# A graph network's first attention layer: projections in one written-out block, relation products as pairs of 64-row tiles, tables by node

## The chip, the core and the metric

The kernel runs on one core of a Trainium2 chip. The core has five engines that work side by side, each with a queue of its own: PE (matrix products into PSUM), DVE and ACT (vector work; both read PSUM), POOL (here it issues the gathers) and SP (here it issues the other DMAs). They wait for each other through semaphores. The metric is the device time of one execution in microseconds (us).

## What is computed

Four graph layers run one after the other on 3125 nodes of 256 features with 50,000 edges; after each comes `x = layernorm(x + layer(x))`. Layer 0 passes messages with an edge gate, layer 1 is the attention with typed nodes that this change is about, layer 2 a graph attention with 8 heads, layer 3 a sum per relation. Layer 1, cut to what matters:

```
k, q, v = typed_matmul(x, k_linears | q_linears | v_linears, node_type)   # 4 node types, 256 x 256 each
q_att = einsum('nhd,rhde->rnhe', q, relation_att)     # 8 relations, 4 heads of 64
v_msg = einsum('nhd,rhde->rnhe', v, relation_msg)
score = sum(q_att[etype, col] * k[row], -1) * relation_pri[etype] / sqrt(64)
alpha = softmax of score over the edges that share a col
agg   = segment_sum(alpha * v_msg[etype, row], col)
out   = sigmoid(skip)[node_type] * typed_matmul(agg, a_linears, node_type)
```

The kernel moves `relation_att` over to the keys: for each node and relation a table row holds the transformed key (256) and the transformed value (256). An edge then gathers one row by relation and source node.

## The kernel before

Nodes are padded to 25 tiles of 128 (NT = 25, P = 128), the edges, sorted by destination, to 416 chunks of 128 (NCH). The program is a row of blocks; all engines meet between two blocks. Around the change they are: the end of layer 0, the preparing block of layer 1, its projection pass, its attention (`Attend1`), and later layers.

**The preparing block** (lines 1883 to 1942). SP loads the query, key and value weights (`wq`, `wk`, `wv`, 12 loads), `pri`, the node types (`types_i`, broadcast to all partitions) and the 64 x 64 relation weights, which go onto the diagonals of zeroed 128 x 128 blocks `w_att` and `w_msg`. PE transposes `w_att` (line 1906), DVE scales it (line 1913). In the same block `Segments` makes masks that mark where a destination's run of edges begins and ends: PE transposes the keys of all edges, DVE compares neighbours, SP stores the masks (line 1223) twelve times, four rows apart for the pass with 4 heads and eight for the pass with 8, and brings the ends of the chunks back (lines 1226 to 1228); DVE then makes `seams`, `whole` and `through` (lines 1204 to 1210). DVE's own order sets the cast of the node types (line 1921) behind these.

**The projection pass** (lines 1944 to 1977) works on the 25 tiles in five lanes that are offset against each other, with one PSUM bank a lane. `Steps` and `node_pass` hold a list of steps per tile and put each engine's part in order, as a loop. A tile's steps: ACT copies the tile of x (line 1954), PE transposes it (line 759), DVE makes four copies of it, each masked to one node type (line 1858), PE multiplies them by `wq` (line 1869); ACT and DVE split the queries into three bf16 parts (lines 1960 to 1963); PE multiplies by `wk` and `wv` (line 1970), ACT copies the result as `kv_t` (line 1974). Then eight relation products follow (line 1835), each 128 x 512 with 128 rows, of which two heads of 64 fill the diagonal blocks and the rest is zero. Each is copied out by ACT or DVE in turn (line 1842) into `stage`, and SP stores 1 MB for the keys' and 1 MB for the values' half of the table (line 1849). The table's rows are ordered by relation, then node.

float32 products stand in the trace as two instructions each.

Of the kernel before, what the change touches and what calls it, by code (L numbers as in the profile page):

```python
# [144 lines left out]
class Build:  # L145


    def __init__(self, nc, ins, out, ctx):
        self.nc, self.ins, self.out, self.ctx = nc, ins, out, ctx
        sb = self.sb  # L150
        self.ticks, self.node_steps = self.sem("ticks"), None
# [21 lines left out]
    def sem(self, name):  # L173
        return self.ctx.enter_context(self.nc.semaphore(name))

# [91 lines left out]
def sort_edges(b, r, load_more):  # L267
# [6 lines left out]
    with ExitStack() as own, nc.Block() as block:  # L274
# [61 lines left out]
        def _(e):  # L336
# [72 lines left out]
            step(e.tensor_scalar(fb[:, :], raw["edge_type_8"][:, :], float(NP), None, ALU.mult))  # L409
# [7 lines left out]
            step(e.tensor_tensor(r.rec[:, :, R_REL], fb[:, :], raw["src"][:, :], ALU.add))  # L417
# [28 lines left out]
class Ranking:  # L446


    def __init__(self, b, r):
# [4 lines left out]
        self.high, self.low, self.looked, self.moved = sem("high"), sem("low"), sem("looked"), sem("moved")  # L454
        self.ranked, self.multiplied, self.chosen = sem("ranked"), sem("multiplied"), sem("chosen")
# [346 lines left out]
class Messages:  # L802
# [7 lines left out]
    def __init__(self, b, own, acc, table, parts, w, slot_rows):  # L810
# [11 lines left out]
        self.hot_t_made, self.fetched, self.joined, self.active = sem("hot_t_made"), sem("fetched"), sem("joined"), sem("active")  # L822
        self.dotted, self.scaled, self.turned, self.kinds = sem("dotted"), sem("scaled"), sem("turned"), sem("kinds")
# [312 lines left out]
class Segments:  # L1136


    def __init__(self, b, ctx, slot_rows):
# [3 lines left out]
        self.masks = {h: b.dram(f"masks{h}", [NCH * h, 4 * P], BF16) for h in (H1, H2)}  # L1143
# [11 lines left out]
    def tensor(self, e, b):  # L1155

        for bank, word in ((4, R_KEY), (5, R_DST)):
# [11 lines left out]
    def open_tables(self, b, own):  # L1169

        sb = lambda n, s, d=F32: b.sb(n, s, d, own)
        self.key, self.same = sb("seg_key", [CP, CG, P]), sb("seg_same", [CP, 3, CG, P])
# [3 lines left out]

    def vector(self, e, b):

        kept, n = self.kept, [0]
        key, segs, same = self.key, self.segs, self.same  # L1180

        def step(last, wait=True):
            n[0] += 1
            last.then_inc(kept, 1)
            if wait:
                e.wait_ge(kept, n[0])

        def finish(out, hit):
            return e.tensor_scalar(out, hit, -1.0, BIG, ALU.add, ALU.mult)
# [3 lines left out]
        e.tensor_copy(self.local_0[:, :], b.ps[0:CP, 5, 0:CG * P:P])  # L1193
        step(e.tensor_copy(key[:, :, :], b.ps[0:CP, 4, :].rearrange("c (g q) -> c g q", g=CG)))
        e.tensor_tensor(same[:, 0, :, 1:P], key[:, :, 1:P], key[:, :, 0:P - 1], ALU.is_equal)
        e.tensor_tensor(same[:, 1, :, :], key[:, :, :], key[:, :, 0:1].to_broadcast([CP, CG, P]), ALU.is_equal)
        step(e.tensor_tensor(same[:, 2, :, :], key[:, :, :], key[:, :, P - 1:P].to_broadcast([CP, CG, P]), ALU.is_equal))
        finish(segs[:, :, 0, 1:P], same[:, 0, :, 1:P])
        finish(segs[:, :, 1, 0:P - 1], same[:, 0, :, 1:P])
        finish(segs[:, :, 2, :], same[:, 1, :, :])  # L1200
        step(finish(segs[:, :, 3, :], same[:, 2, :, :]), wait=False)

        e.wait_ge(self.back, 16 * 3)
# [3 lines left out]
        step(e.tensor_copy(self.opens[:, :], self.local_f[:, 0:NCH:WIN]))  # L1207
        finish(self.seams[:, :], self.seams[:, :])
        step(finish(self.whole[:, :], self.whole[:, :]))
        step(e.tensor_tensor(self.through[:, :], self.seams[:, :], self.whole[:, :], ALU.add))  # L1210

    def sync(self, e):
# [6 lines left out]
        n = 3  # L1219
# [1089 lines left out]
```

## Time and profile before

| | us |
|---|---|
| median of 3 runs | 4438.19 (4436.42 to 4439.93) |
| profiled execution, its own time | 4438.67 |
| its span | 4436.9 |
| preparing block of layer 1, from its first load to the pass | 1456.9 to 1511.0 |
| projection pass | 1511.0 to 1980.6 |
| attention of layer 1 | from 1980.6 |

Over the whole span PE is busy 74%, DVE 61%, POOL 46%, ACT 43%, at a mean granted clock of 0.853. These shares mix stages with different limits, so the stages are read apart. A timeline row gives start, length, engine, line and operation; `x16` means that 16 instructions in a row are merged, and the bracket gives the idle time before it and what ended it. A recorded matmul is longer than the distance to the next one, as its end lies behind its last column.

### The profile page before, as it was taken

The page shows a single profiled execution, that of the slowest core. Times are in us where ns is not written, and L with a number is a line of the kernel's source. Part 1 is how long each engine was busy: PE and PEld are TensorE (multiplying, and loading weights), DVE is VectorE, ACT ScalarE, POOL GpSimd, SP SyncE. Part 2 cuts the span into 40 slices and gives each one's busy share as a digit, 9 for nine tenths or more (in the row PEclk, how much of TensorE's full clock was granted, in tenths as well). Part 3 has the DMA queues.
Part 4 walks back from the last instruction along what each step waited for, and adds up shares of the span by engine and source line. Part 5 has one row for each costly group of instructions (what it writes and reads, how often), then busy time and mean ns, then how long its engine had stood idle before and what let it go on. Part 6 is the DMA issues. An engine that isn't in the chain of part 4 may idle for free. (4 is left out here: it accounts for less than half of the span.)

```text
span 4436.9 us, 63807 instructions
## 1 busy us (share of the span) xinstructions
PE 3266.8 (74%) x16322; PEld 2098.1 (47%) x16322; DVE 2726.4 (61%) x7959; ACT 1895.2 (43%) x5899; POOL 2048.0 (46%) x2072
## 2 busy tenths in 40 slices
PE   1116109999888499976888887858888889788874
PEld 1114005555566377754555554646666655333331
DVE  9993019999733222227888884448888875444444
ACT  0002005555555122214777773127777766433332
POOL 1777767777500000015555550046665610277773
PEclk9999559999988699987888888979999989865665
DMA  4331027777600333356666661056666633333333
GB/s 137 106 102 37 29 60 235 239 237 238 170 0 0 99 114 113 113 183 208 188 187 184 188 172 47 31 183 195 194 193 193 196 86 133 134 104 102 103 103 81
DMA packets 294420, 601.10 MB, mean 135 GB/s; under 512 B 62358, under 2 KB 163370, under 8 KB 293226
## 3 DMA queue, kind: packets, MB, share of 16 engines
q0 software_dynamic: 132464, 386.82, 31.0%
q1 hardware_dynamic: 161657, 210.77, 14.4%
q8 instruction: 129, 2.11, 0.2%
q14 instruction: 170, 1.38, 0.1%
HBM read 486.99 MB, written 110.44 MB: 135 GB/s over the span
## 5 line engine op out<-in xcount | busy, mean ns | idle before, releaser
L1315 POOL DMA_INDIRECT a_rows<-table,met x568 | 547.0, 963 | 1150.6 <-POOLq L626 798.2
L2184 POOL DMA_INDIRECT rows_in<-table,met x416 | 411.5, 989 | 390.2 <-SPq L2238 263.7
L2207 PE MATMUL ps<-rows_in,hot_w 128*128 128x256 f32 x832 | 442.2, 642 | 111.0 <-ACT hot_w L2196 53.7
L587 POOL DMA_INDIRECT records<-rec,rows x391 | 412.4, 1055 | 213.5 <-issue 118.5
L831 POOL DMA_INDIRECT rows_in<-table,met x416 | 412.9, 993 | 141.6 <-issue 78.3
L2207 PEld LDWEIGHTS ps<-rows_in,hot_w 128*128 128x128 f32 x832 | 194.9, 287 | 358.4 <-ACT hot_w L2196 181.6
L2235 DVE TENSOR_TENSOR acc<-acc,ps 128x256 f32 x416 | 175.3, 421 | 303.1 <-PE ps L2207 296.4
L1785 PE MATMUL ps<-a_rows,a_hot 128*128 128x260 f32 x1136 | 327.1, 415 | 18.9 <-DVE acc L1791 10.6
L1791 DVE TENSOR_TENSOR acc<-acc,ps 128x520 f32 x416 | 287.6, 691 | 71.9 <-PE ps L1785 52.6
L1315 POOL DMA_INDIRECT xs<-table,met x264 | 253.8, 961 | 166.4 <-PE ps L1701 56.8
L2196 ACT ACTIVATE hot_w<-hot,met 128x128 f32<-128x128 f32 x416 | 166.6, 401 | 381.7 <-PE ps L2207 333.2
L1842 DVE COPY stage<-ps 128x512 f32<-128x512 f32 x150 | 102.7, 688 | 329.2 <-PE ps L1835 328.7
L850 ACT ACTIVATE z<-z 128x512 f32<-128x512 f32 x208 | 131.2, 631 | 394.9 <-DVE z L958 394.9
L1522 ACT CAST a_hot<-ps 128x512 f32<-128x512 bf16 x208 | 121.8, 585 | 391.9 <-PE ps L1553 391.8
L1780 ACT ACTIVATE a_rows<-a_rows 128x64 f32<-128x64 f32 x1136 | 281.4, 336 | 0.6
L1697 ACT ACTIVATE a_rows<-a_rows 128x64 f32<-128x64 f32 x1136 | 281.3, 336 | 0.6
L1701 PE MATMUL ps<-a_rows,a_hot 128*128 128x260 f32 x568 | 225.8, 492 | 33.6 <-DVE acc L1704 23.7
L915 PE MATMUL ps<-rows_in,hot_w 128*128 128x272 f32 x832 | 244.5, 417 | 3.4 <-ACT hot_w L865 3.4
L891 PE MATMUL ps<-by_dst,hot_t 128*128 x1248 | 212.0, 279 | 41.6 <-issue 39.4
L1664 PE MATMUL ps<-q_parts,a_hot_t 128*128 x1248 | 204.3, 302 | 44.4 <-DVE a_hot_t L1392 27.1
L1785 PEld LDWEIGHTS ps<-a_rows,a_hot 128*128 128x128 f32 x1136 | 200.3, 196 | 67.9 <-ACT a_rows L1780 34.3
L944 DVE TENSOR_TENSOR acc<-acc,ps 128x272 f32 x416 | 180.8, 435 | 47.2 <-DVE acc L944 43.6
(385 smaller groups left out, 7079.8 us busy)
## 6 DMA issues: line engine op xcount, KB each, us to landing
table<-stage SPq DMA_DIRECT2D x75, 1024.0 KB, 4.4
a_dst_row<-slot_rows SPq DMA_DIRECT2D x104, 256.0 KB, 3.7
dst_row<-slot_rows SPq DMA_DIRECT2D x52, 256.0 KB
rows_in<-table,met POOLq DMA_INDIRECT x832, 3.5
by_dst<-lo_rows SPq DMA_DIRECT2D x24, 512.0 KB, 4.2
by_dst<-dst_rows SPq DMA_DIRECT2D x24, 512.0 KB, 5.0
a_rows<-table,met POOLq DMA_INDIRECT x568, 3.8
table<-stage SPq DMA_DIRECT2D x25, 260.0 KB, 2.0
```

Source lines behind the costliest of these rows:

```text
L587: e.indirect_dma_start(b.meta, bass.IndirectOffsetOnAxis(ap=r.rows[:, c:c + 1], axis=0), r.rec[:, c, :], None).then_inc(s, 16)
L831: e.indirect_dma_start(self.rows[:, n % self.RING, 0:2 * D], None, self.table, bass.IndirectOffsetOnAxis(ap=self.b.met[:, n, R_SRC:R_SRC + ...
L891: e.matmul(out, self.hot_t[:, half, k, :], row[:, m * D:(m + 1) * D], start=(m == 0), stop=False)
L915: e.matmul(b.ps[:, 4 + n % 4, 0:D + ET], self.hot_w[:, n % self.AHEAD, :], self.rows[:, n % self.RING, D:2 * D + ET], start=True, stop=Tru ...
L1315: e.indirect_dma_start(self.row(n, 0, self.width), None, self.table, bass.IndirectOffsetOnAxis(ap=b.met[:, n, self.word:self.word + 1], ax ...
L1697: last = e.mul(value, value, row[:, 2 * D + h:2 * D + h + 1])
L1701: return e.matmul(self.b.ps[:, 2 + n % 2, 0:D + H1], hot, self.row(n, D, 2 * D + H1), start=True, stop=True)
L1780: last = e.mul(value, value, row[:, h:h + 1])
L1785: last = e.matmul(self.b.ps[:, 2 + 2 * (n % 2) + g, 0:GW2], hot, self.group(n, g), start=True, stop=True)
L1791: return e.tensor_tensor(both, both, self.b.ps[:, at:at + G2, 0:GW2], ALU.add)
L2184: e.indirect_dma_start(self.rows[:, n % self.RING, :], None, self.table, bass.IndirectOffsetOnAxis(ap=self.b.met[:, n, R_REL:R_REL + 1], a ...
L2207: e.matmul(b.ps[:, n % self.BANKS, 0:D], self.hot_w[:, n % GRP_H, :], self.rows[:, n % self.RING, :], start=True, stop=True).then_inc(self ...
```

## The change

- The preparing block and the pass become one block, the class `Projections`, with every engine's instructions for the 25 tiles written out. PE's order per tile: transpose of the next tile, queries of this tile, relation products of the tile before, keys and values of this tile. Transposes read x directly.
- Relation weights are held as 64 rows, without zeroed blocks. The products of two heads form a pair: two products over rows 0 to 63 and 64 to 127, each 128 x 512 over 8 relations, into two banks. ACT copies the even heads, DVE the odd ones. Two pairs of banks are used in turn.
- `stage` has three slots of a whole tile (keys and values), stored by one DMA of 2 MB, contiguous per node: the table's rows are ordered by node, then relation. The same order is used for layer 3's table, and the index word R_REL is made to match.
- The node types are loaded first. The masks are stored once, and each head's copy is made when a window loads them. The chunks' ends are used by DVE after tile 8.
- Several passes share semaphores by name (`shared`).

```diff
-            step(e.tensor_scalar(fb[:, :], raw["edge_type_8"][:, :], float(NP), None, ALU.mult))
+            step(e.tensor_scalar(fb[:, :], raw["src"][:, :], float(NR), None, ALU.mult))
...
-            step(e.tensor_tensor(r.rec[:, :, R_REL], fb[:, :], raw["src"][:, :], ALU.add))
+            step(e.tensor_tensor(r.rec[:, :, R_REL], fb[:, :], raw["edge_type_8"][:, :], ALU.add))
...
-        for h, dram in self.masks.items():
-            rows = dram.rearrange("(g p h) f -> h p g f", g=CG, h=h)
-            for k in range(h):
-                e.dma_start(rows[k], flat).then_inc(self.stored, 16)
-                n += 1
-        e.wait_ge(self.stored, 16 * n)
+        e.dma_start(self.masks.rearrange("(g p) f -> p g f", g=CG), flat).then_inc(self.stored, 16)
+        e.wait_ge(self.stored, 16 * 4)
...
-                        seg.masks[H][r0:r0 + WIN * H, :]).then_inc(self.mask_in[w % 2], 16)
+                        seg.masks[w * WIN:(w + 1) * WIN, :].unsqueeze(1).to_broadcast([WIN, H, 4 * P])).then_inc(self.mask_in[w % 2], 16)
...
-        rows = table.rearrange("(r n) f -> n r f", r=NR)
+        rows = table.rearrange("(n r) f -> n r f", r=NR)
...
+class Projections:
+    SLOTS = 3
+    X, Q, KV, PAIRS = 0, 1, 2, ((3, 4), (5, 6))
...
+    def sync(self, e):
...
+        load_all(e, self.types_in, [(self.types_i[:, :], on_all(ins["node_type_4"]))])
+        load_all(e, self.wq_in, [(self.wq[:, ty, :, :], typed("L1_gnn_q_linears", ty)) for ty in range(NTY)])
...
+        self.seg.sync(e)
+        for t in range(NT):
+            e.wait_ge(self.even_kept, self.e0 + 4 * (t + 1))
+            e.wait_ge(self.odd_kept, self.o0 + 4 * (t + 1))
+            e.dma_start(self.table[t * P * NR:(t + 1) * P * NR, :].rearrange("(p r) f -> p (r f)", r=NR),
+                        self.stage[:, t % self.SLOTS, :, :].rearrange("p r f -> p (r f)")).then_inc(b.stored[t % TL], 16)
+        b.wait_stores(e)
...
+        def relate(t, pair):
+            m, o = pair // 2, pair % 2
+            past = 4 * t + pair - 1
+            if past > 0:
+                e.wait_ge(self.even_kept, self.e0 + past)
+                e.wait_ge(self.odd_kept, self.o0 + past)
+            weights = (self.w_att, self.w_msg)[m]
+            for odd in range(2):
+                rows = slice(odd * DK, (odd + 1) * DK)
+                last = e.matmul(ps[:, self.PAIRS[pair % 2][odd], :], self.kv_t[rows, t % 2, m, o, :],
+                                weights[rows, o, :, :].rearrange("p r f -> p (r f)"), start=True, stop=True)
+            last.then_inc(self.related, 1)
...
+        self.seg.tensor(e, b)
+        turn_x(0)
+        for t in range(NT + 1):
+            if t + 1 < NT:
+                turn_x(t + 1)
+            if t < NT:
+                queries(t)
+            if t == 1:
+                e.wait_ge(self.att_made, 4)
+            if t:
+                e.wait_ge(self.kv_kept, self.k0 + t)
+                for pair in range(4):
+                    relate(t - 1, pair)
+            if t < NT:
+                project(t)
+            if t == 0:
+                turn_att()
...
-                with nc.Block() as block:
-                    @block.gpsimd
-                    def _(e):
-                        e.memset(w_att[:, :, :, :], 0.0).then_inc(zeroed, 1)
-                        e.memset(w_msg[:, :, :, :], 0.0).then_inc(zeroed, 1)
...
-            relation_tables(b, steps, lambda at, o: kv_t[:, at.lane, 0, o, :], w_att, stage, stored, table[:, 0:D], (was, 32))
-            relation_tables(b, steps, lambda at, o: kv_t[:, at.lane, 1, o, :], w_msg, stage, stored, table[:, D:2 * D], (was + 16, 32))
-            node_pass(b, steps, after={"sync": b.wait_stores})
+            Projections(b, own, seg, types, q_parts, table).launch()
```

PE in the projection pass before, around one tile: `L1835` are relation products of tiles in different lanes, `L759` the transposes, `L1869` the queries, `L1970` keys and values.

```order
L1835 MATMUL ps<-w_att,kv_t 128x512 x2
L759 MATMUL ps<-ident,kv_t 128x128 x2
L1835 MATMUL ps<-w_att,kv_t 128x512 x2
L1869 MATMUL ps<-wq,x_ty 128x256 x8
L1970 MATMUL ps<-x_ty,wk 128x128 x16
L1970 MATMUL ps<-x_ty,wv 128x128 x16
L1835 MATMUL ps<-w_msg,kv_t 128x512
```

PE in the changed block, tile 0 and the first half of tile 1: `L1968` are the transposes, `L1980` the queries, `L1995` keys and values, `L2004` the attention weights' transposes, `L2017` the 64-row relation products.

```order
L1980 MATMUL ps<-wq,x_ty 128x256 x8
L1995 MATMUL ps<-x_ty,wk 128x128 x16
L1995 MATMUL ps<-x_ty,wv 128x128 x16
L2004 MATMUL ps<-ident,stage 128x128 x16
L1968 MATMUL ps<-ident,xs 128x128 x2
L1980 MATMUL ps<-wq,x_ty 128x256 x8
L2017 MATMUL ps<-w_att,kv_t 128x512 x4
L2017 MATMUL ps<-w_msg,kv_t 128x512 x4
L1995 MATMUL ps<-x_ty,wk 128x128 x16
```

The relation products of a tile now stand in one run behind the next tile's queries, where they were spread among the steps of other lanes, and the attention weights are transposed behind tile 0's keys and values, where a block of its own did it.

SP in the preparing block before, with the first store of the pass behind it:

```order
L215 DMA wq<-in_L_gnn_q_linears 128x2x256 x4
L215 DMA wk<-in_L_gnn_k_linears 128x2x256 x4
L215 DMA wv<-in_L_gnn_v_linears 128x2x256 x4
L215 DMA pri<-in_L_gnn_relation_pri 128x32
L215 DMA types_i<-in_node_type 128x3125
L215 DMA w_att<-in_L_gnn_relation_att 64x8x64 x4
L215 DMA w_msg<-in_L_gnn_relation_msg 64x8x64 x4
L1218 DMA chunk_ends<-seg_key 104x4x1 x2
L1218 DMA chunk_ends<-seg_local 104x4x1
L1223 DMA masks<-segs 104x4x512 x12
L1226 DMA seg_first<-chunk_ends 8x416
```

SP in the changed block:

```order
L221 DMA stage<-in_node_type 128x3125
L221 DMA wq<-in_L_gnn_q_linears 128x2x256 x4
L221 DMA wk<-in_L_gnn_k_linears 128x2x256 x4
L221 DMA wv<-in_L_gnn_v_linears 128x2x256 x4
L221 DMA pri<-in_L_gnn_relation_pri 128x32
L221 DMA stage<-in_L_gnn_relation_att 64x8x64 x4
L221 DMA w_msg<-in_L_gnn_relation_msg 64x8x64 x4
L1228 DMA chunk_ends<-seg_key 104x4x1 x2
L1228 DMA chunk_ends<-seg_local 104x4x1
L1229 DMA masks<-segs 104x4x512
L1231 DMA seg_first<-chunk_ends 8x416
```

The node types moved from the fifth place to the first (into a free slot of `stage`), and the mask stores shrank from twelve to one.

## Rows read from the trace of the kernel before

**Rows 1.** Stretches: length, each engine's busy time (instructions), granted clock, DMA share, GB/s.

```profile
1456.90:1511.00 54.10, 5.57 (x24) 4.79 (x24) 10.40 (x24) 0.00 (x1) 3.70 (x3) 0.50 0.75 203
1540.00:1955.00 415.00, 415.00 (x2318) 315.04 (x2317) 106.15 (x227) 90.02 (x185) 0.00 (x0) 1.00 0.34 113
1980.60:2700.00 719.40, 557.26 (x2760) 345.58 (x2760) 576.15 (x1515) 479.23 (x1844) 395.07 (x416) 0.83 0.64 187
```

The engines in these rows are, in order, PE, PE's weight loads, DVE, ACT and POOL.

**Rows 2.** Timeline of PE over one tile of the projection pass.

```profile
1793.72 1.02 PE L1835 MATMUL ps<-w_att,kv_t 128*128 128x512 f32 x2
1794.58 1.88 PE L1835 MATMUL ps<-w_msg,kv_t 128*128 128x512 f32 x4
...
1800.81 3.62 PE L1869 MATMUL ps<-wq,x_ty 128*128 128x256 f32 x16
1804.27 3.73 PE L1970 MATMUL ps<-x_ty,wk 128*128 128x128 f32 x32
1807.84 3.74 PE L1970 MATMUL ps<-x_ty,wv 128*128 128x128 f32 x32
1811.41 0.59 PE L1835 MATMUL ps<-w_msg,kv_t 128*128 128x512 f32 x1
```

**Rows 3.** Timeline of SP in the preparing block.

```profile
1456.92 1.94 SPq L215 DMA_DIRECT2D wq<-in_L_gnn_q_linears  x4
...
1464.32 0.43 SPq L215 DMA_DIRECT2D types_i<-in_node_type  x1
...
1477.62 17.32 SPq L1223 DMA_DIRECT2D masks<-segs  x12
```

**Rows 4.** Timeline of PE and DVE from the loads to the first queries.

```profile
1478.94 3.65 PE L1906 MATMUL ps<-ident,w_att 128*128 128x128 f32 x16 [20.06 <-DMA w_msg<-in_L_gnn_relation_msg]
...
1505.86 1.79 DVE L1921 CAST types<-types_i 128x3125 bf16<-128x3125 int32 x1
...
1513.65 6.37 PE L1869 MATMUL ps<-wq,x_ty 128*128 128x256 f32 x16 [1.50 <-DVE x_ty L1858]
```

**Rows 5.** Timeline at the end of the pass and the next block's first DMA.

```profile
1968.15 1.13 PE L1835 MATMUL ps<-w_msg,kv_t 128*128 128x512 f32 x2 [3.18 <-ACT stage L1842]
1969.31 0.69 DVE L1842 COPY stage<-ps 128x512 f32<-128x512 f32 x1 [3.62 <-PE ps L1835]
1970.06 0.50 PEld L1835 LDWEIGHTS ps<-w_msg,kv_t 128*128 128x128 f32 x2 [1.61 <-DVE stage L1842]
...
1980.59 0.34 SPq L1321 DMA_DIRECT2D a_kept_rows<-xs  x1
```

**Rows 6.** Groups in the stretch 1540 to 1955: busy, mean ns | idle before, releaser.

```profile
L1842 DVE COPY stage<-ps 128x512 f32<-128x512 f32 x93 | 63.4, 687 | 275.9 <-PE ps L1835 275.4
L1858 DVE SCALAR_TENSOR_TENSOR x_ty<-types,ps 128x256 f32<-128x256 f32 (+1 forms) x88 | 30.9, 412 | 10.2 <-PE ps L759 10.2
L1842 ACT COPY stage<-ps 128x512 f32<-128x512 f32 x93 | 54.4, 585 | 91.1 <-PE ps L1835 60.3 <-DMA table<-stage 30.7
```

**Rows 7.** Timeline of PE in layer 0: products over 128, 16, 128 rows.

```profile
1374.13 0.71 PE L1085 MATMUL ps<-sn_t,msg 128*128 128x128 f32 x4 [0.20 <-ACT t_t L1078]
1374.78 0.48 PE L1086 MATMUL ps<-t_t,r 16*128 16x128 f32 x2
1375.19 0.71 PE L1085 MATMUL ps<-sn_t,msg 128*128 128x128 f32 x4
```

**Rows 8.** DMA issues: size of each, median us from issue to landing.

```profile
table<-stage SPq DMA_DIRECT2D x75, 1024.0 KB, 4.4
...
table<-stage SPq DMA_DIRECT2D x25, 260.0 KB, 2.0
...
types_i<-in_node_type SPq DMA_DIRECT2D x1, 1562.5 KB, 9.0
```

**Rows 9.** Groups of gathers on POOL, layer 0 (by node) and layer 3 (by relation).

```profile
L831 POOL DMA_INDIRECT rows_in<-table,met x416 | 412.9, 993 | 141.6 <-issue 78.3 <-PE ps L915 49.5 <-POOLq L626 13.7
L2184 POOL DMA_INDIRECT rows_in<-table,met x416 | 411.5, 989 | 390.2 <-SPq L2238 263.7 <-issue 121.0 <-PE ps L2207 5.5
```

More of the change, by code:

```diff
@@ L1142, in __init__ @@
         self.opens = sb("opens", [H2, NW])
[L1143 removed]
+        self.masks = b.dram("masks", [NCH, 4 * P], BF16)
         self.dst_rows = slot_rows.dst
@@ L1155, in tensor @@
     def tensor(self, e, b):
-        for bank, word in ((4, R_KEY), (5, R_DST)):
+        for bank, word in ((self.KEY, R_KEY), (self.LOCAL, R_DST)):
             for g in range(CG):
@@ L1175, in open_tables, with finish @@
         self.first, self.last, self.local_f = (sb(f"seg_{k}", [H2, NCH]) for k in ("first", "last", "open"))
+    def finish(self, e, out, hit):
+        return e.tensor_scalar(out, hit, -1.0, BIG, ALU.add, ALU.mult)
     def vector(self, e, b):
[L1179 to L1189, printed above, removed]
+        kept, key, segs, same, finish = self.kept, self.key, self.segs, self.same, self.finish
         e.wait_ge(self.turned, 1)
@@ L1948, in layer1 @@
-            early.close()
-            stage = sbo("stage2", [P, TL, NR, D])
-            x_ty, kv_t = sbo("x_ty", [P, TL, NTY, KD, P]), sbo("kv_t", [P, TL, 2, KD, P])
-            xt = kv_t[:, :, 0, :, :].rearrange("p l k n -> p l (k n)")
-            steps, stored, was = Steps(b, "pre1", TL, skewed=True), b.stored, b.stores
-            b.stores += 32 * (NT // TL)
-            steps.add("scalar", lambda e, at: e.copy(xt[:, at.lane, :], b.tile(b.xs, at.item)), apart=True)
-            turn_tile(b, steps, lambda at: xt[:, at.lane, :], None, None)
@@ L1956, in layer1 @@
-            typed_steps(b, steps, types, x_ty)
-            steps.add("tensor", lambda e, at: typed_rows(e, b, at, (0, D), x_ty, wq))
-            q_rest = kv_t[:, :, 1, :, :].rearrange("p l k n -> p l (k n)")
-            q_part = lambda at, k: b.tile(q_parts, at.item)[:, k * D:(k + 1) * D]
-            steps.add("scalar", lambda e, at: e.copy(q_part(at, 0), b.ps[:, at.lane, 0:D]), apart=True)
-            steps.add("vector", lambda e, at: e.tensor_tensor(q_rest[:, at.lane, :], b.ps[:, at.lane, 0:D], q_part(at, 0), ALU.subtract), apart=True)
@@ L1962, in layer1 @@
-            steps.add("scalar", lambda e, at: e.copy(q_part(at, 1), q_rest[:, at.lane, :]), apart=True)
-            steps.add("vector", lambda e, at: e.tensor_tensor(q_part(at, 2), q_rest[:, at.lane, :], q_part(at, 1), ALU.subtract), apart=True)
-            def turned(e, at):
-                for m, wt in enumerate((wk, wv)):
-                    for o in range(KD):
-                        out = b.ps[:, at.lane, (m * KD + o) * P:(m * KD + o + 1) * P]
-                        for n, (ty, k) in enumerate((ty, k) for ty in range(NTY) for k in range(KD)):
-                            last = e.matmul(out, wt[:, ty, k, o * P:(o + 1) * P], x_ty[:, at.lane, ty, k, :],
-                                            start=(n == 0), stop=(n == NTY * KD - 1))
-                return last
```

273 lines of the change are left out of this document (200 added, 73 removed).

## The prediction

> **What bounds the kernel now.** I read the stretches first, then one tile of the pass, then the block ahead of it, then the ends. In [rows 1] the reader is to see two very different stretches. From 1540 to 1955 us, the middle of the projection pass, PE is busy 415.00 of 415.00 us at a granted clock of 1.00 (the upper of its two levels, 2.4 GHz), and DVE and ACT are busy about a quarter of the time or less. Nothing but PE's own work sets the pace there. From 1456.9 to 1511, the preparing block, PE has 5.57 us of work in 54.1 us.
>
> [Rows 2] is one tile on PE, and the differences of its starts price each step. From 1793.72 to 1800.81 stand eight relation products and two transposes: 7.09 us. Two instructions (one float32 product) take 1794.58 - 1793.72 = 0.86 us, so one instruction takes 0.43, sixteen take 6.88, and the transposes 0.21. The queries take 1804.27 - 1800.81 = 3.46 us, keys and values 3.57 each, 7.14 together. The tile's period is 1811.41 - 1793.72 = 17.69 us, and 25 of them are 442 us. The pass lasts from 1511.0 to 1980.6 (the next block's first DMA [rows 5]), 469.6 us, so 27 us go into filling and emptying it.
>
> In the preparing block, SP issues the loads in a row, then twelve stores of the same masks, 17.32 us of issuing alone [rows 3]. Only behind these do the ends come back, and DVE, which waits for them, casts the node types at 1505.86 [rows 4]. The first query product starts at 1513.65 [rows 4], 56.7 us after the block's first load at 1456.92 [rows 3].
>
> **The start.** One block replaces two, and the node types are loaded first. They took 9.0 us to land [rows 8], so they are there at 1466; the segment masks' first part on DVE is done by then. Cast 1.79 us [rows 4] and four maskings of 0.41 [rows 6] lead to 1469.5. The first queries come after a stretch at a clock of 0.50 [rows 1], the low level (1.2 GHz), and take 6.4 us as the first ones do now [rows 4]: 1476. All loads had landed by 1478.9, when the attention weights' transposes began [rows 4]; issued nearly in the same order, key and value weights are there by 1477 at the latest. Their product takes 7.1 to 10 us by the clock, taken as 7.5; the sixteen transposes take 1.8 us at the full clock (3.65 at the low one [rows 4]). So tile 1's queries start at about **1487** (bounds 1480, if the loads are faster alone, and 1497, if the clock stays low through both). DVE's eight scalings of 64 rows lie under tile 1's queries. The twelve stores become one, and the ends of the chunks are used only after tile 8; these are off the path. The POOL memset is short and SP's wait for it is over before SP gets there.
>
> **The period.** Queries 3.46, keys and values 7.14 and transposes 0.21 stay: 10.8 us. The relation products become four pairs, each of two products over 64 rows, rows 0 to 63 and rows 64 to 127, into two banks. The trace has no two small products side by side. Its nearest rows give the ends. The low one: a pair has the 128 rows by 512 columns of one full product, 0.86 us [rows 2]. The high one: the two go one after the other, and a 16-row product is no cheaper than a 128-row one (both spend 0.11 an instruction in [rows 7], once the changes of size are taken off): 1.72. I take the low end, since the full product is the nearest row: it shows all 128 rows working at once, and the two halves share no row and no bank. The page TensorEngine Tiling (Array Packing), Key Properties, of the Trainium skill says that tiles work independently and in parallel; by that a pair would cost the same 0.86 us.
>
> Both products come as two instructions each, so the odd one starts when the even one is at its second half. Pairs then follow every 0.86 us, or every 1.08 if the next weights load only when the instruction ahead has started, as loads do now; I take the middle. A change of tile size costs too: in [rows 7] four 128-row instructions take 0.65 us to the next start where 0.45 is their own time (3.57/32 = 0.112 each [rows 2]), and two 16-row ones 0.41 where it is 0.22. That is 0.2 us a change, two changes per tile. The same page says there that a change of the tiling mode drains the engine, and these rows agree with 0.2 us.
>
> Then the copies. ACT takes the even banks (0.585 us), DVE the odd ones (0.687) [rows 6]; each pair has two banks and there are two such sets. So pair 3 waits for the copies of pair 1. From [rows 5], a matmul recorded as ending at 1969.28 (0.16 past its last column) lets DVE start at 1969.31, and PE's next weight load starts 0.06 after the copy. With 0.11 for that load the gap from a pair's last column to the pair after next is 0.19 + 0.69 + 0.06 + 0.11 = 1.05 us. Stepping through: pair 1's last column is at 1.29, pair 3 starts at 2.34 instead of 1.72, pair 4 follows at 3.20 and ends at 4.49; with the longer spacing, 4.9. I take 4.7, plus 0.4 for the two changes. The tiling page, PSUM Bottleneck, of the Trainium skill warns that tiling speeds up TensorE but not the copies out of PSUM. In this count the copies cost 0.6 us of a tile; without them the period would be 15.3. **Period: 10.8 + 4.7 + 0.4 = 15.9 us** (15.3 to 16.8 with copies in runs of 64 columns a third slower). DVE needs 4 copies, 4 maskings and two steps of a masking's size, 5.2 us of it; ACT less.
>
> **The end.** The last 24 periods end at 1487 + 381.6 = 1868.6. The last tile's relations and copies add 5.6. Its store is now 2 MB: 260 KB land in 2.0 us and 1024 KB in 4.4 [rows 8], so 2048 KB in about 7.6, and with the block's change 8: **1882** against 1980.6, a gain of 98 us.
>
> **The rest.** The tables by node move the rows that the gathers fetch. The stage behind the pass has DVE busy 576 and POOL 395 of 719 us [rows 1]; a gather there stays covered. In the last layer POOL issues 416 gathers back to back. By rows of a table by node a gather took 993 ns, by rows of a table by relation 989 [rows 9]: 2 us at most, taken as nothing. Masks read four or eight times from one row move the same bytes to the chip. Writing 25 tiles out instead of looping adds no instruction to the tile. Nothing else is touched.
>
> **The rivals.** (1) *The halves don't overlap.* A pair takes 1.72, the copies are covered, the period is 10.8 + 6.9 + 0.4 = 18.1, longer than now. 1487 + 24 x 18.1 + 7.9 + 8 = 1937, so only the start's gain is left, minus the switches: 4395 us. For it: no row shows an overlap, and the change's products have no other in the kernel. Against: separate rows and banks. (2) *Slower.* Every 64-row instruction pays what a change of size pays, since its position changes all the time: 16 x (0.43 + 0.2) = 10.1, period 21.1. That ends at 1487 + 506 + 11.2 + 8 = 2012, 32 us late: 4471 us. It decides from a period of 19.8 us on, which is relations and changes over 9.0 us. For it are [rows 7]; against it, the size stays the same within the four pairs. (3) *The clock falls* in the pass, as in the stretch behind, where PE is busy 557 of 719 us at 0.83 [rows 1]. PE would wait some 0.6 of 15.9 us here, far less; a mean of 0.95 would add 5% of 382, 19 us: 4360. This lies in the range.
>
> **How the numbers follow.** The profiled execution took 4438.67 us, its span 4436.9; the median of the runs is 4438.19, 0.5 less, which I neglect. 4438.7 - 98 = **4340 us**. Chances: the forecast with (3) as its slow end 0.77, rival (1) 0.14, rival (2) 0.06, no change for a mixture of these 0.03. The forecast's own bounds: a period 0.6 shorter gives 14 us, an early start 7, so 4322 with some of both; the slow side is 4366. To hold 8 in 10 the range takes in rival (1) with a few us: 4322 to 4400. A measurement of this kernel tells about 0.2% (9 us) from no change. Faster 0.91: the forecast and rival (1). Slower 0.06, same 0.03.
>
> **What would show it.** In the profile after: the first queries near 1470, tile 1's near 1487; starts of queries 15.9 us apart; within a tile the even and odd product of a pair overlapping, four pairs in under 5 us, and a wait of PE for a copy ahead of the third pair. Relation instructions 0.43 us apart in single file would show rival (1); 0.6 apart, rival (2). The attention stage behind should last as long as before. The forecast is wrong if that stage or the last layer moves by more than 5 us, or if the period is outside 15.3 to 16.8.

## The result, and the profile after

The changed kernel takes **4314.25 us** (median; 4309.02 to 4317.91), the kernel before beside it 4439.33 us (4434.36 to 4447.48): a ratio of 0.9715 (95% interval 0.9705 to 0.9726), 125 us less. The forecast was 4340 us with a range from 4322 to 4400. The sign and the mechanism came as forecast; the gain was larger, and the time lies 8 us below the range.

The profiled execution took 4322.47 us with a span of 4320.5. The 8 us above the median lie outside the pass: single executions differ by some us in all that stands ahead of it and behind it. So the runs below are compared by one stretch as well, **the pass**: from the first load of its block to the first DMA of the next block. It repeats within 0.3 us: 399.35 us here and 399.56 in a second run of the same kernel (e_again), whose profiled execution took 4315.64 us. Before it was 1980.59 - 1456.92 = 523.67 [rows 3, 5], so 124.3 of the 125 us are there.

The stretches, with the columns of [rows 1]:

```profile
1460.20:1486.30 26.10, 17.24 (x110) 15.65 (x111) 9.09 (x22) 1.36 (x3) 1.81 (x1) 0.73 1.04 230
1502.30:1846.00 343.70, 341.64 (x2242) 268.37 (x2241) 114.03 (x233) 81.08 (x161) 0.00 (x0) 1.00 0.34 141
1859.60:2577.10 717.50, 560.39 (x2760) 348.04 (x2760) 576.96 (x1514) 475.83 (x1838) 395.07 (x416) 0.83 0.64 187
```

The preparing stretch is down from 54 us to 26. The two don't end at the same event: the 54 us end ahead of the first tile's queries, the 26 already hold the first tile's queries, keys and values, and the second tile's queries follow without a break. In the middle of the pass PE is still busy without a gap that counts, 341.64 of 343.70 us, at a granted clock of 1.00. The attention stage behind lasts 717.5 us where it lasted 715.6.

One tile on PE, answering to [rows 2]:

```profile
1712.44 3.62 PE L1980 MATMUL ps<-wq,x_ty 128*128 128x256 f32 x16
1715.99 1.99 PE L2017 MATMUL ps<-w_att,kv_t 64*128 64x512 f32 x8
1718.07 1.99 PE L2017 MATMUL ps<-w_msg,kv_t 64*128 64x512 f32 x8
1719.99 3.84 PE L1995 MATMUL ps<-x_ty,wk 128*128 128x128 f32 x32
1723.67 3.74 PE L1995 MATMUL ps<-x_ty,wv 128*128 128x128 f32 x32
...
1727.46 3.62 PE L1980 MATMUL ps<-wq,x_ty 128*128 128x256 f32 x16
```

The period is 1727.46 - 1712.44 = **15.02 us**, where 15.9 was forecast and 17.69 stood before. From the first relation product to the first key product it is 4.00 us; eight products took 6.88 before.

How the pairs run is seen in PE's weight loads of the same tile. Each row gives the start, the length and the count of loads that follow one another or lie upon one another:

```profile
1715.99 0.30 PEld L2017 LDWEIGHTS ps<-w_att,kv_t 64*128 64x128 f32 x4 [0.33 <-issue]
1716.53 0.19 PEld L2017 LDWEIGHTS ps<-w_att,kv_t 64*128 64x128 f32 x2 [0.24 <-issue]
1716.95 0.19 PEld L2017 LDWEIGHTS ps<-w_att,kv_t 64*128 64x128 f32 x2 [0.23 <-issue]
1718.04 0.33 PEld L2017 LDWEIGHTS ps<-w_msg,kv_t 64*128 64x128 f32 x4 [0.89 <-ACT stage L2102]
```

One load takes 186 ns (median), and two end within 0.19 us: they lie side by side. The even and the odd product start together, and their second instructions start together too; such couples follow each other every 0.43 us. The last row is the third pair's wait for the copies of the first.

The start, answering to [rows 3] (SP) and [rows 4] (PE, DVE):

```profile
1460.29 0.35 SPq L221 DMA_DIRECT2D stage<-in_node_type  x1
...
1480.76 0.61 SPq L1229 DMA_DIRECT2D masks<-segs  x1
1491.92 0.27 SPq L1231 DMA_DIRECT2D seg_first<-chunk_ends  x1
```

```profile
1471.12 5.23 PE L1980 MATMUL ps<-wq,x_ty 128*128 128x256 f32 x16
1477.12 3.84 PE L1995 MATMUL ps<-x_ty,wk 128*128 128x128 f32 x32 [0.78 <-DMA wv<-in_L_gnn_v_linears]
...
1484.37 1.91 PE L2004 MATMUL ps<-ident,stage 128*128 128x128 f32 x16
1486.12 0.38 PE L1968 MATMUL ps<-ident,xs 128*128 128x128 f32 x2
1486.34 3.62 PE L1980 MATMUL ps<-wq,x_ty 128*128 128x256 f32 x16
```

The first queries stand 10.8 us behind the block's first load (56.7 before), tile 1's 26.05 us. The end, answering to [rows 5]:

```profile
1852.10 0.69 DVE L2088 COPY stage<-ps 128x512 f32<-128x512 f32 x1 [0.17 <-PE ps L2017]
1859.64 0.32 SPq L1326 DMA_DIRECT2D a_kept_rows<-xs  x1
```

The DMA landings, answering to [rows 8], and the gathers of layer 0 and layer 3, answering to [rows 9]:

```profile
table<-stage SPq DMA_DIRECT2D x25, 2048.0 KB, 6.3
...
table<-stage SPq DMA_DIRECT2D x25, 1024.0 KB, 3.8
...
stage<-in_node_type SPq DMA_DIRECT2D x1, 1562.5 KB, 7.0
```

```profile
L2344 POOL DMA_INDIRECT rows_in<-table,met x416 | 411.7, 990 | 388.8 <-SPq L2398 262.3
...
L839 POOL DMA_INDIRECT rows_in<-table,met x416 | 414.0, 995 | 141.0 <-issue 78.6
```

A gather costs what it cost (995 and 990 ns against 993 and 989). The copies of 128 x 512 cost what they cost as well: 692 ns on DVE and 586 on ACT, in runs of 64 columns, against 687 and 585 [rows 6]; the prediction's slow bound (a third dearer) had no ground.

### The profile page after: what moved, and what is told of

It is laid out like the page before. It is cut to its first block and busy times, and to the rows that moved or that the text cites. A ratio compares the mean times of both kernels' runs of the same rounds, so it can differ in the third digit from the quotient of the medians.

```text
span 4320.5 us, 63282 instructions
## 1 busy us (share of the span) xinstructions
PE 3208.0 (74%) x16322; PEld 2068.1 (48%) x16322; DVE 2734.8 (63%) x7964; ACT 1886.7 (44%) x5874; POOL 2047.8 (47%) x2070
## 5 line engine op out<-in xcount | busy, mean ns | idle before, releaser
L2367 PE MATMUL ps<-rows_in,hot_w 128*128 128x256 f32 x832 | 453.2, 657 | 99.8 <-ACT hot_w L2356 48.3
L1789 PE MATMUL ps<-a_rows,a_hot 128*128 128x260 f32 x1136 | 336.7, 425 | 18.4 <-DVE acc L1795 10.4
L1705 PE MATMUL ps<-a_rows,a_hot 128*128 128x260 f32 x568 | 229.2, 500 | 32.1 <-DVE acc L1708 23.0
L1708 DVE TENSOR_TENSOR acc<-acc,ps 128x260 f32 x416 | 174.1, 418 | 46.9 <-PE ps L1705 37.1
```

What stands on the lines that cost most here:

```text
L1705: return e.matmul(self.b.ps[:, 2 + n % 2, 0:D + H1], hot, self.row(n, D, 2 * D + H1), start=True, stop=True)
L1789: last = e.matmul(self.b.ps[:, 2 + 2 * (n % 2) + g, 0:GW2], hot, self.group(n, g), start=True, stop=True)
L2367: e.matmul(b.ps[:, n % self.BANKS, 0:D], self.hot_w[:, n % GRP_H, :], self.rows[:, n % self.RING, :], start=True, stop=True).then_inc(self ...
```

## The experiments

My theory after the result: the pass gains 66 us from pairs that run side by side, about 40 from a start that no longer waits for the ends of the chunks, and the table's order is worth nothing. Within the period there would be four pairs (3.43 us), two changes of tile size (0.4) and the third pair's wait for a copy. The expectations took that period from the second full tile of the trace (1502.35 to 1517.30), 14.95 us with 0.30 of waiting; in the steady pass it is 15.02, with 0.37. Rivals stand in the expectations. The last two columns are read from the traces.

| run | median, us | ratio to before (95%) | pass, us | period, us |
|---|---|---|---|---|
| the changed kernel | 4314.25 | 0.9715 (0.9705 to 0.9726) | 399.35 | 15.02 |
| e_full_rows | 4378.55 | 0.9865 (0.9847 to 0.9883) | 465.91 | 17.69 |
| e_one_half (odd heads left out) | 4391.10 | 0.9894 (0.9876 to 0.9912) | 475.29 | 18.08 |
| e_before_masks_once | 4419.62 | 0.9956 (0.9939 to 0.9973) | 509.83 | as before |
| e_twelve_ends_first | 4354.12 | 0.9803 (0.9781 to 0.9824) | 440.98 | 15.02 |
| e_three_sets | 4309.34 | 0.9706 (0.9693 to 0.9720) | 389.80 | 14.65 |
| e_split_relations | 4314.19 | 0.9720 (0.9705 to 0.9736) | 399.49 | 15.05 |
| e_even_odd_by_two | 4348.16 | 0.9799 (0.9784 to 0.9815) | 435.88 | 16.48 |
| e_even_even_odd_odd | 4349.43 | 0.9800 (0.9785 to 0.9815) | 436.35 | 16.50 |
| e_again (changed kernel) | 4317.61 | 0.9725 (0.9712 to 0.9738) | 399.56 | 15.02 |
| e_relation_major | 4320.74 | 0.9728 (0.9714 to 0.9741) | 400.27 | 15.02 |
| e_masks_twelve | 4317.42 | 0.9723 (0.9710 to 0.9736) | 399.75 | 15.02 |
| e_three_sets_halves | 4305.72 | 0.9698 (0.9684 to 0.9711) | 389.61 | 14.65 |

**e_full_rows**: the pairs alone undone. Not shown are the zeroing of the wider weights and the room that is made for them.

```diff
-        self.w_att, self.w_msg = (sb(n, [P, KD, NR, DK]) for n in ("w_att", "w_msg"))
+        self.w_att, self.w_msg = (sb(n, [P, KD, NR, P]) for n in ("w_att", "w_msg"))
...
-                last = e.matmul(ps[:, self.PAIRS[pair % 2][odd], :], self.kv_t[rows, t % 2, m, o, :],
-                                weights[rows, o, :, :].rearrange("p r f -> p (r f)"), start=True, stop=True)
+                last = e.matmul(ps[:, self.PAIRS[pair % 2][odd], :], self.kv_t[:, t % 2, m, o, :],
+                                weights[:, o, odd * 4:(odd + 1) * 4, :].rearrange("p r f -> p (r f)"), start=True, stop=True)
```

> The changed kernel with the pairs alone undone: eight relation products of 128 rows by 512 columns per tile, as before, over weights that are zero off the diagonal; the rest of the change stays. My theory, the pairs run side by side and are the whole of the shorter period: PE's tile goes back to 3.46 + 7.14 + 0.21 + 16 x 0.43 = 17.7 us (changed kernel: 14.95 from one queries start to the next), without any change of tile size; 24 periods of 2.75 us more, 66 us, so 4380 us, 0.987 of the kernel before; the start of the pass stays within 3 us (one more memset on POOL). Rival, the period is shorter because the pass is written out: the period stays near 15 us and the time near 4314.

PE over one tile:

```profile
1501.51 3.62 PE L1984 MATMUL ps<-wq,x_ty 128*128 128x256 f32 x16
1504.97 3.60 PE L2020 MATMUL ps<-w_att,kv_t 128*128 128x512 f32 x8
1508.40 3.60 PE L2020 MATMUL ps<-w_msg,kv_t 128*128 128x512 f32 x8
1511.83 3.73 PE L1999 MATMUL ps<-x_ty,wk 128*128 128x128 f32 x32
...
1519.20 3.62 PE L1984 MATMUL ps<-wq,x_ty 128*128 128x256 f32 x16
```

4378.55 us against 4380 expected; the period is 17.69 us again and the pass 66.6 us longer than the changed kernel's. The written-out pass alone does not shorten the period; the pairs do. The products go back to 6.86 us, with no time lost at their ends.

**e_one_half**: both products of a pair on rows 0 to 63; this kernel leaves out the odd heads' part of the tables.

```diff
-                rows = slice(odd * DK, (odd + 1) * DK)
+                rows = slice(0, DK)
```

> The changed kernel, but both products of a pair read rows 0 to 63 of the weights and of the keys or values, so the odd heads' part of the tables isn't computed (the even heads' stands in its place). Same instruction count, same shapes, same banks; only the rows differ. My theory, two products run side by side because they stand on different row halves: here they go one after the other, 1.72 us a pair, the period is 10.8 + 6.9 + 0.4 = 18.1 us, and the time 4314 + 24 x 3.15 = 4390 us, 0.989 of the kernel before. Rival, a product over 64 rows is simply half as dear as one over 128: the period stays at 15 us and the time at 4314.

PE over one tile:

```profile
1701.84 3.62 PE L1980 MATMUL ps<-wq,x_ty 128*128 128x256 f32 x16
1705.39 3.70 PE L2017 MATMUL ps<-w_att,kv_t 64*128 64x512 f32 x8
1708.93 3.59 PE L2017 MATMUL ps<-w_msg,kv_t 64*128 64x512 f32 x8
1712.45 3.84 PE L1995 MATMUL ps<-x_ty,wk 128*128 128x128 f32 x32
...
1719.92 2.32 PE L1980 MATMUL ps<-wq,x_ty 128*128 128x256 f32 x10
```

The period is 18.08 us (18.1 expected). Sixteen instructions of 64 rows go in single file at the 0.43 us of a 128-row one: half the rows save nothing by themselves. This is rival (1) of the prediction, made to happen. It also prices the change of tile size alone: 1712.45 - 1705.39 = 7.06 us where sixteen times 0.429 is 6.86, and 0.1 more on either side (3.55 from the queries' start against 3.46, 3.67 for the keys' products against 3.57): 0.4 us a tile, two changes of 0.2.

**e_even_odd_by_two** and **e_even_even_odd_odd**: two pairs behind one wait, the second run in another order.

```diff
-            past = 4 * t + pair - 1
+            past = 4 * t + pair
...
-            for odd in range(2):
+            for odd, o in ((0, 0), (1, 0), (0, 1), (1, 1)):
...
-            last.then_inc(self.related, 1)
+            last.then_inc(self.related, 2)
```

and in the second run

```diff
-            for odd, o in ((0, 0), (1, 0), (0, 1), (1, 1)):
+            for odd, o in ((0, 0), (0, 1), (1, 0), (1, 1)):
```

> The changed kernel with the pairs issued two at a time behind one wait (both sets of banks free), and one release for both, in the order even, odd, even, odd; the partner of the next run. Two pairs take 1.72 us, the next two wait for both copies of DVE: 0.19 + 2 x 0.69 + 0.06 + 0.11 = 1.74 us between the groups where 0.30 is lost now. Period 14.95 + 1.44 = 16.4, 24 x 1.44 = 35 us more: 4349, 0.980.

> As the run before it, but the four products of two pairs in the order even, even, odd, odd. If PE takes products in the order of the program and only then runs neighbours on different row halves side by side, the second even product waits for the first, the first odd one runs beside the second even one and the second odd one alone: 2.58 us for two pairs, not 1.72, and the period 1.72 us longer, 18.1 us: 4390, 0.989. If each row half takes its own next product whatever stands between them in the program, two pairs take 1.72 us and the time is that of the run before, 4349. If only single instructions can overlap at the joint, 3.0 us for two pairs, period 19.0, 4411.

PE in the first of them, and in the second:

```profile
1715.12 1.99 PE L2017 MATMUL ps<-w_att,kv_t 64*128 64x512 f32 x8
1718.66 1.99 PE L2017 MATMUL ps<-w_msg,kv_t 64*128 64x512 f32 x8 [1.55 <-ACT stage L2102]
```

```profile
1704.57 1.99 PE L2017 MATMUL ps<-w_att,kv_t 64*128 64x512 f32 x8
1708.12 1.99 PE L2017 MATMUL ps<-w_msg,kv_t 64*128 64x512 f32 x8 [1.56 <-ACT stage L2102]
```

Both orders take 1.99 us for two pairs (1.72, 0.1 for the change of tile size, and 0.16 by which the last record's end lies behind its last column), and the times are the same: 4348.16 and 4349.43, 4349 expected. That PE takes products in the order of the program falls: it would have given 2.58 us or 3.0. A row half goes on with its own next product, though two products of the other half stand ahead of it in the program.

**e_three_sets**: a third set of banks.

```diff
+    SETS = ((3, 4), (5, 6), (7, 0), (3, 4))
...
-            past = 4 * t + pair - 1
+            past = {0: 4 * t, 3: 4 * t + 1}.get(pair, 0)
...
+            if pair == 2:
+                e.wait_ge(self.masked, self.m0 + min(t + 3, NT))
...
+            if t >= 3:
+                e.wait_ge(self.odd_kept, self.o0 + 4 * (t - 3) + 3)
```

> The changed kernel with a third set of two PSUM banks for the pairs (bank 7, and bank 0, which the maskings have read by then), so that a tile's third pair writes banks that nothing has to be copied out of first. My theory: of the 3.93 us from a tile's first relation product to its first key product, four pairs are 3.43 and half of the changes of tile size 0.2 (both as in the run with one row half), so 0.30 us is the third pair's wait for the first pair's copies. It goes: period 14.95 - 0.30 = 14.65 us, 25 times 0.3 is 7.5 us less than the changed kernel, 4307, 0.970 of the kernel before. Rival: the 0.30 us belong to the pairs themselves (the second weights of a row half load late), and stay: 4314, 0.9715.

PE over one tile:

```profile
1700.82 3.62 PE L1983 MATMUL ps<-wq,x_ty 128*128 128x256 f32 x16
1704.37 1.99 PE L2022 MATMUL ps<-w_att,kv_t 64*128 64x512 f32 x8
1706.19 1.88 PE L2022 MATMUL ps<-w_msg,kv_t 64*128 64x512 f32 x8
1708.00 3.84 PE L1998 MATMUL ps<-x_ty,wk 128*128 128x128 f32 x32
...
1715.47 3.62 PE L1983 MATMUL ps<-wq,x_ty 128*128 128x256 f32 x16
```

The period is 14.65 us, as expected: the third pair follows the first by 1.82 us and not 2.08, and the keys' products come 3.63 us behind the first relation product and not 4.00. So the wait is worth 0.37 us a tile. The pass is 9.6 us shorter, 25 times that and a little, since the first full tile loses more to this wait. In the time, 0.9706 lies below 0.9715 and 0.9725, but the intervals overlap; the trace settles it, the time alone does not.

**e_split_relations**: two pairs, the keys, two pairs, the values.

```diff
-                for pair in range(4):
-                    relate(t - 1, pair)
-            if t < NT:
-                project(t)
+                relate(t - 1, 0)
+                relate(t - 1, 1)
+            if t < NT:
+                project(t, 0)
+            if t:
+                relate(t - 1, 2)
+                relate(t - 1, 3)
+            if t < NT:
+                project(t, 1)
```

> The changed kernel with another order within a tile: two pairs, the keys' products, two pairs, the values' products. The third pair then never waits for a copy, but there are four changes of tile size a tile and not two. My theory, 0.2 us a change, 0.30 us for the wait: period 14.95 - 0.30 + 0.40 = 15.05 us, 2.5 us more than the changed kernel, 4317, 0.972. Rival, a change costs nothing where the next product's weights load ahead: period 14.65, 4307, 0.970.

PE over one tile:

```profile
1704.33 1.99 PE L2020 MATMUL ps<-w_msg,kv_t 64*128 64x512 f32 x8
...
1719.38 1.99 PE L2020 MATMUL ps<-w_msg,kv_t 64*128 64x512 f32 x8
```

The period is 1719.38 - 1704.33 = 15.05 us: the wait of 0.37 is gone and two changes of 0.2 have come. The time is the changed kernel's (pass 399.49): the two cost the same, and the few hundredths of a tile come back in the first one, in which the wait was longest.

**e_before_masks_once**: the kernel before, with the masks stored once.

```diff
-        for h, dram in self.masks.items():
-            rows = dram.rearrange("(g p h) f -> h p g f", g=CG, h=h)
-            for k in range(h):
-                e.dma_start(rows[k], flat).then_inc(self.stored, 16)
-                n += 1
-        e.wait_ge(self.stored, 16 * n)
+        e.dma_start(self.masks.rearrange("(g p) f -> p g f", g=CG), flat).then_inc(self.stored, 16)
+        e.wait_ge(self.stored, 16 * 4)
```

> The kernel before with one edit: the masks are stored once, and the loads in the attention stage repeat the row per head. Before, SP's wait for its fifteen stores is over at 1501.6, 6.6 us after the last issue; in the changed kernel, with four stores, it is over 10.5 us after the last issue. So here about 1478.2 + 10.5 = 1488.7: 13 us earlier, and all that follows with it, since DVE casts the node types only behind the ends: 4426 us (4421 to 4434), 0.997. Rival, the eleven stores are hidden behind the three stores of the ends, which are issued ahead of them: no difference, 4439.

Timeline of SP and DVE in its preparing block:

```profile
1480.58 0.57 SPq L1219 DMA_DIRECT2D masks<-segs  x1
1490.55 0.27 SPq L1221 DMA_DIRECT2D seg_first<-chunk_ends  x1
...
1494.82 1.79 DVE L1915 CAST types<-types_i 128x3125 bf16<-128x3125 int32 x1
```

The pass is 13.84 us shorter (13 expected). The time is 17.8 us shorter: 4419.62 lies a little below the 4421 to 4434 that were expected, but its interval takes in the pass's gain. The eleven stores were on the path, but cost less than the 16 us that they took to issue, since SP's wait for the four stores that are left is over only 10 us after their issue.

**e_twelve_ends_first**: the changed kernel with the start of before.

```diff
+        for h, dram in self.masks.items():
+            rows = dram.rearrange("(g p h) f -> h p g f", g=CG, h=h)
...
         e.wait_ge(self.seg.kept, 4)
+        self.seg.vector_ends(e)
         masks(0)
...
-            if t == 8:
-                self.seg.vector_ends(e)
```

> The changed kernel with the start of before put back: twelve stores of masks, and DVE works on the ends of the chunks ahead of the first maskings and not after tile 8. My theory: the last store is issued at about 1498.5, the wait is over 6.6 us later, the ends are loaded and worked on by 1509, the first queries start at 1511 instead of 1471, and tile 1's at 1527 instead of 1486: 40 us more, 4354 us, 0.981 of the kernel before. Rival, the pass waits for its weights in any case (key and value weights, attention weights), and the order of DVE's work is worth less than 10 us: under 4325.

DVE ahead of the first maskings:

```profile
1464.29 1.73 DVE L2078 CAST types<-stage 128x3125 bf16<-128x3125 int32 x1
1505.27 0.06 DVE L1211 MEMSET seams<- 8x1 bf16 x1 [39.26 <-DMA seg_open<-chunk_ends]
```

The time is 4354.12 (4354 expected), the pass 41.6 us longer. DVE waits 39 us for the ends with the node types long cast.

**e_masks_twelve**: the twelve stores alone, the order of the start as changed.

```diff
-        self.masks = b.dram("masks", [NCH, 4 * P], BF16)
+        self.masks = {h: b.dram(f"masks{h}", [NCH * h, 4 * P], BF16) for h in (H1, H2)}
```

> The changed kernel with the twelve stores of masks and their loads without repetition put back, the rest of its start as it is. In the kernel before, storing once moved the first queries by 13.9 us; here my theory is that the stores lie beside PE's first tiles, since nothing waits for the ends before tile 9: 4314 us, within 5 of the changed kernel, first queries 10.8 us after the block's first load as there. Rival, the stores of the masks hold SP back from the first tables' stores and the third buffer fills: PE's first tiles wait, 10 us or more: over 4324.

No difference: 0.9723 beside 0.9725, pass 399.75. The first table's store goes out some 12 us later, and nothing waits for it. Of the edits at the start it is the order (ends used after tile 8) that pays; storing once pays only where something waits for the stores.

**e_again** and **e_relation_major**: the changed kernel, and the same with tables by relation.

```diff
-            step(e.tensor_scalar(fb[:, :], raw["src"][:, :], float(NR), None, ALU.mult))
+            step(e.tensor_scalar(fb[:, :], raw["edge_type_8"][:, :], float(NP), None, ALU.mult))
...
-            step(e.tensor_tensor(r.rec[:, :, R_REL], fb[:, :], raw["edge_type_8"][:, :], ALU.add))
+            step(e.tensor_tensor(r.rec[:, :, R_REL], fb[:, :], raw["src"][:, :], ALU.add))
...
-            e.dma_start(self.table[t * P * NR:(t + 1) * P * NR, :].rearrange("(p r) f -> p (r f)", r=NR),
-                        self.stage[:, t % self.SLOTS, :, :].rearrange("p r f -> p (r f)"))
+            e.dma_start(self.table.rearrange("(r n) f -> n r f", r=NR)[t * P:(t + 1) * P, :, :],
+                        self.stage[:, t % self.SLOTS, :, :])
```

> The changed kernel itself, as the partner of the next two on the same chip: 4314 us, 0.9715 of the kernel before, the period 14.95 us.

> The changed kernel with both tables by relation again: the record's row is the edge's type times the nodes plus the node, and a tile's store goes out as 1024 pieces of 2 KB and not as 128 of 16 KB. My theory, as in the prediction, the order of the table's rows is worth nothing: the gathers stay near 990 ns, the stores lie beside PE's work, only the last store of the pass lands some 1 to 2 us later: 4315 us (4309 to 4322). Rival, rows by node lie together for edges of one source and save the gathers or the stores something that the pass or the last layer feels: 10 us or more slower than the changed kernel, over 4324.

0.9728 beside 0.9725, pass 0.7 us longer. A store of 2 MB in pieces of 2 KB lands in 6.9 us and not 6.3, and only the last one of the pass is felt. The order of the rows is worth nothing that this kernel can show.

**e_three_sets_halves**: the third set, and the last store in two halves.

```diff
+        for m, sem in enumerate((self.keys_out, b.stored[t % TL])):
+            e.wait_ge(self.even_kept, self.e0 + 4 * t + 2 * (m + 1))
+            e.wait_ge(self.odd_kept, self.o0 + 4 * t + 2 * (m + 1))
+            e.dma_start(rows[:, :, m * D:(m + 1) * D], self.stage[:, t % self.SLOTS, :, m * D:(m + 1) * D]).then_inc(sem, 16)
```

> The changed kernel with the third set of banks (as in that run), and the last tile's store in two halves, keys first, so that the second half is 1 MB and not 2. In the changed kernel the next block's first DMA follows the last copy's end by 6.85 us, with a landing of 6.3; 1 MB of the other tables lands in 3.8. My theory: the period is 14.65 us (7.5 us in all) and that gap 4.4 (2.5 us): 10 us less than the changed kernel, 4304 to 4307, 0.970 of the kernel before. Rival, the halves' rows of 1 KB land so much slower than whole rows of 16 KB that the second ends no earlier, or the two share the queue: the gap stays near 6.9, 4307 to 4310.

Timeline from DVE's last copy to the next block's first DMA:

```profile
1840.44 0.69 DVE L2100 COPY stage<-ps 128x512 f32<-128x512 f32 x1 [0.17 <-PE ps L2029]
1847.86 0.33 SPq L1326 DMA_DIRECT2D a_kept_rows<-xs  x1
```

A miss. From the end of DVE's last copy (1841.13) the gap is 6.73 us and not 4.4; with one store it was 6.85. The halves buy 0.1 us, and the pass is 389.61 against 389.80. The trace shows both parts of the rival. The first half, issued at 1839.49, lands after 4.9 us, the second, issued at 1841.21, after 6.2:

```profile
DMA to landing us min/median/max: 4.9/5.5/6.2
```

So the first is under way until 1844.4, half of the time that the second takes. And in pieces of 1 KB the core's DMA moves 336 GB/s without a break from 1841.0 to 1847.0, where the changed kernel's last store, in pieces of 16 KB, goes at 419. With 4305.72 us (0.9698, interval 0.9684 to 0.9711) this is the fastest median of the study, and within the 4304 to 4307 that were expected, though one of the two gains behind that number did not come. Its gain over the changed kernel is that of the third set of banks, which was worth 9.6 us in the pass and not 7.5.

## Why the prediction was too careful

**The start** was right in what it leans on: the stores and the ends off the path. The 41.6 us of e_twelve_ends_first show it, beside the nothing of e_masks_twelve. What it is worth that the node types are loaded first no run shows; DVE still waits 0.90 us for them, until 1467.37. Its size was 4 us too small: 26.05 us to tile 1's queries where 30.1 was forecast. The node types were there 7 us after their issue and not 9.0, the first queries took 5.2 us and not 6.4 (the granted clock of the stretch is 0.73 and not 0.50), and the key and value weights were there 16.8 us after the first load, where "1477 at the latest" meant 20.

**The period: here a step failed**, and it carries most of the miss. "Both products come as two instructions each, so the odd one starts when the even one is at its second half" is wrong. Both start within 0.01 us in a tile's first two pairs and within 0.04 in the last two, and the four instructions of a pair take 0.86 us together. The even-even-odd-odd run shows why: a row half takes its next product by itself. With that sentence three terms of the sum were mis-sized: the stagger, 0.43 us, is nothing; the wider spacing of the pairs, some 0.2, is nothing; and the copy wait, which was counted from a pair that ended late, is 0.37 and not 0.62. Together 0.88 us a tile: relations and changes take 15.02 - 10.8 = 4.2 us, not 5.1. The copy wait came near by two errors that offset each other: with the stagger alone taken out, the same working gives 0.86 + 1.05 - 1.72 = 0.19 for it. In the trace the third pair starts 2.08 behind the first where e_three_sets has 1.82, and the keys' products follow it by 1.92 where they follow by 1.81 there: 0.26 and 0.11. The other terms of that step were right to a tenth: queries, keys and values 10.8, a pair 0.86, a change of tile size 0.2 (e_one_half), and the handoff from a pair's last column to the pair after next, 1.05 as worked out and about 1.1 as measured (the first pair, with the change of size ahead of its second half, ends 0.96 behind its start; 1715.99 + 0.96 = 1716.95 to 1718.07).

The low bound of 15.3 us was put down as the period without a copy wait, with the stagger in it. So the range had no room for a better case: its fast end was a sum with one guess too many, not a floor. The floor that the rows gave was 10.8 + 3.43 + 0.4 = 14.6, and e_three_sets reaches it.

The Trainium skill's rule (TensorEngine Tiling (Array Packing), Key Properties) that tiles work independently and load weights in parallel is borne out, beyond what I made of it: 0.86 us a pair, two loads within 0.19, and the order of the program without effect. Taken at its word it spoke against the stagger. Its other rule there, that a change of the tiling mode drains the engine, agrees with 0.2 us a change. Its PSUM Bottleneck section warns of the copies; they cost 0.37 us a tile, and nothing with a third set of banks.

**The end** was 1.2 us too long in the sum: from the end of DVE's last copy (1852.79) to the next block's first DMA it is 6.85 us where 8 was taken. The store landed in 6.3 us and not 7.6.

**The rest** was right: gathers, table order and masks move nothing, and the attention stage and what follows moved by 1.8 and 2.7 us, within the 5 named. Over the runs the stage lasts 713 to 720 us, whatever the edit.

In sum: 124.3 us in the pass where 98.4 were forecast. Of the difference of 25.9 us 4.0 are the start's, 1.2 the end's and 20.7 the period's (24 x 0.88 is 21.1; the first full tile of 16.0 us gave 1.0 of it back, and 0.6 came from tiles of 14.95 us and from the last one, behind which no transposes stand). Rivals (1) and (2) did not come about, as the pairs' rows show; (3) neither, the granted clock stayed at 1.00 through the pass. In the sum of (2), 10.8 + 10.1 is 20.9 and not 21.1, so that rival's time stood some 5 us too high.

Not taken apart by a run: of the 124.3 us the pairs hold 66.6 and the start's order 41.6, which leaves 16. By the traces about 4 of these lie ahead of the first queries (56.7 us behind the first load before, 52.4 in e_twelve_ends_first), and about 12 behind them (467.0 us from there to the next block's first DMA before, 454.9 in e_full_rows, whose relation products are of the same size): the two blocks, and the way in which the pass before filled and emptied. Which of its steps they belong to stays open.

## What to carry to other kernels

Where PE bounds a stage and a product uses half of its rows for zeros, two products on the two row halves, into two banks, cost here what one full product costs; allow 0.2 us for each change of tile size, and group the small products so that there are few. Then give the copies enough banks: at this pace, with two sets of two banks, the third pair comes back to the first one's bank before that is copied out. At a block's start, ask of each engine's first wait whether what stands behind it needs it: moving DVE's wait for the ends behind tile 8 was worth 41 us, while storing eleven copies fewer was worth 14 or nothing, by whether something waited.

## What the runs showed of the hardware that I had not expected

- Two 64-row float32 products on different row halves start within 0.01 us (0.04 behind a wait) and run together through both of their instructions. They do so even when two products of one half stand ahead of both of the other in the program (1.99 us for two pairs in either order).
- A 64-row product alone is no cheaper than a 128-row one: 0.43 us an instruction in both (e_one_half).
- Splitting a 2 MB store into two of 1 MB, the first issued 1.7 us earlier, brought the last landing forward by 0.1 us, though 1 MB by itself lands in 3.8 and 2 MB in 6.3. The second half stood behind the first, and its pieces of 1 KB went at 336 GB/s where pieces of 16 KB went at 419.
